# Query stacking with one DMA per tile part, and one DMA for a group's maxima, in an attention and mixture-of-experts layer

## The diff under test

The columns of Wq and the entries of bq are permuted at the start, in each tile from 32g + r to 4r + g, so that the four pairs of a tile interleave over the partitions. A tile's part is then stacked by one DMA from 128 partitions in place of four from 32: 6 a batch in place of 24. The four DMAs of a group's maxima become one. The rope table has a second layout for the permuted rows (1,024 KB in place of 512), the shuffle for queries another mask, and VectorE makes three more copies at the start, two for Wq and one for bq.

```diff
@@ constants(), rotation()
-    rope = np.zeros((P, 2, T), np.float32)
+    rope = np.zeros((P, 2, 2, T), np.float32)
     for r in range(P):
...
+        for kind, d in enumerate(((r // 4) % HD, r % HD)):
...
+def rotation(kind):
+
+    if kind == 0:
+        return [(i + 16) % 32 for i in range(32)]
@@ sync
-                    load(wq[:, :, :], Wq.rearrange("(k p) n -> p k n", p=P))
+                    load(qrot[:, 0, :].rearrange("p (k n) -> p k n", k=KD), Wq.rearrange("(k p) n -> p k n", p=P))
...
                 for part, src in ((0, qhi), (1, qhi), (2, qlo)):
-                    for g in range(4):
-                        sp.dma_start(QQ[par][32 * part:32 * part + 32, 4 * t + g, :].bitcast(F32),
-                                     src[32 * g:32 * g + 32, t, :].bitcast(F32)).then_inc(stack_in[t], 16)
+                    sp.dma_start(QQ[par][32 * part:32 * part + 32, 4 * t:4 * t + 4, :].bitcast(F32),
+                                 src[:, t, :].bitcast(F32)).then_inc(stack_in[t], 16)
...
-                for r in range(4):
-                    sp.dma_start(QQ[par][96 + r:97 + r, 2 * g:2 * g + 2, :].bitcast(F32),
-                                 mT[2 * r:2 * r + 2, :].bitcast(F32)).then_inc(m_in, 16)
+                sp.dma_start(QQ[par][96:100, 2 * g:2 * g + 2, :].bitcast(F32), mT[:, :].bitcast(F32)).then_inc(m_in, 16)
@@ vector
-                dve.stream_shuffle(qrot[:, t, :], qraw[:, t, :], ROT).then_inc(shuffled, 1)
+                dve.stream_shuffle(qrot[:, t, :], qraw[:, t, :], ROT[t // 2]).then_inc(shuffled, 1)
...
+                dve.tensor_copy(brow[E * KF:E * KF + KD, :].rearrange("a (r g) -> a r g", g=4),
+                                qrot[E * KF:E * KF + KD, 1, 0:P].rearrange("a (g r) -> a r g", g=4)).then_inc(prep, 1)
...
+                for k in range(KD):
+                    dve.tensor_copy(wq[:, k, :].rearrange("p (t r g) -> p t r g", t=2, g=4),
+                                    qrot[:, 0, D * k:D * k + D].rearrange("p (t g r) -> p t r g", t=2, g=4))\
+                       .then_inc(prep, 1)
@@ tensor
+                pe.wait_ge(prep, 9)
                 pe.transpose(M[0][:, 0:NBIAS], brow[:, :], ident[0:NBIAS, 0:NBIAS]).then_inc(bias_row, 1)
```

More of the change, by code:

```diff
@@ L63 @@
 POOL_PART = 1280
-PREP = 15
+PREP = 18
 ROUTE = 32
@@ L106, in constants @@
     cos, sin = np.cos(freqs).astype(np.float32).T, np.sin(freqs).astype(np.float32).T
-    rope = np.zeros((P, 2, T), np.float32)
+    rope = np.zeros((P, 2, 2, T), np.float32)
     for r in range(P):
[L109 to L114, removed]
+        for kind, d in enumerate(((r // 4) % HD, r % HD)):
+            if d < half:
+                rope[r, kind, 0] = cos[d]
+                rope[r, kind, 1] = -sin[d] if d < half // 2 else sin[d]
+            else:
+                rope[r, kind, 0] = 1
     return c, b, rope
-def rotation():
+def rotation(kind):
+    if kind == 0:
+        return [(i + 16) % 32 for i in range(32)]
     q = HD // 4
@@ L175, in layer @@
         KK = [[sb(f"K{p}{s}", [P, T], F32R) for s in range(2)] for p in range(2)]
-        ropes = sb("ropes", [P, 2, T])
+        ropes = sb("ropes", [P, 2, 2, T])
         wq = sb("wq", [P, KD, D])
@@ L412, in _ @@
                     load(brow[0:E * KF, :], b1.rearrange("e (k p) -> (e k) p", p=P))
-                    load(brow[E * KF:E * KF + KD, :], bq.rearrange("(k p) -> k p", p=P))
+                    load(qrot[E * KF:E * KF + KD, 1, 0:P], bq.rearrange("(k p) -> k p", p=P))
                     for at, n, bias in ((0, 6, bk), (6 * HD, 2, bv)):
@@ L416, in _ @@
                              bias.partition_broadcast(n).unsqueeze(0))
-                    load(ropes[:, :, :], rope)
+                    load(ropes[:, :, :, :], rope)
                     load(wo[:, :, :], Wo.rearrange("(k p) n -> p k n", p=P))
@@ L662, in evac_mT @@
                 if not (isinstance(n, int) and n == 0):
-                    act.wait_ge(m_in, 64 * n)
+                    act.wait_ge(m_in, 16 * n)
                 act.activation(mT[:, :], M[0][0:8, :], ACT.Copy).then_inc(mt_sb, 1)
@@ L783, in sin_one @@
                 kept, rot = qraw[0:rows, t, :], qrot[0:rows, t, :]
-                dve.tensor_tensor(kept, kept, ropes[0:rows, 0, :], ALU.mult).then_inc(cos_mul, 1)
-                dve.tensor_tensor(rot, rot, ropes[0:rows, 1, :], ALU.mult).then_inc(sin_mul, 1)
+                dve.tensor_tensor(kept, kept, ropes[0:rows, t // 2, 0, :], ALU.mult).then_inc(cos_mul, 1)
+                dve.tensor_tensor(rot, rot, ropes[0:rows, t // 2, 1, :], ALU.mult).then_inc(sin_mul, 1)
             def add_one(b, i, t, rows):
@@ L802, in split_q @@
                 if not (isinstance(b, int) and b == 0):
-                    dve.wait_ge(stack_in[t], 16 * 12 * b)
+                    dve.wait_ge(stack_in[t], 16 * 3 * b)
                 dve.tensor_copy(qhi[:, t, :], qraw[:, t, :]).then_inc(hi_s, 1)
@@ L1078, in last @@
                 route_places(b)
-            ROT = rotation()
+            ROT = [rotation(0), rotation(1)]
             steps(dve, prologue, step, last)
@@ L1275, in scores_bank @@
                 if n % (2 * UNIT_BANKS) == 0:
-                    pe.wait_ge(stack_in[n // (2 * UNIT_BANKS)], 16 * 12 * b + 16 * 12)
+                    pe.wait_ge(stack_in[n // (2 * UNIT_BANKS)], 16 * 3 * b + 16 * 3)
                 if not (isinstance(b, int) and b == 0 and n < 3):
@@ L1308, in soft_bank @@
                 if k == 0:
-                    pe.wait_ge(m_in, 64 * (GROUPS * s + g) + 64)
+                    pe.wait_ge(m_in, 16 * (GROUPS * s + g) + 16)
                 if not (isinstance(s, int) and s == 0 and n < 2):
```

## The computation

```
x = x + attention(layernorm(x))      # 8 x 512 x 256, 16 query heads of 16, one k and one v head
    q, k, v = x @ Wq + bq, x @ Wk + bk, x @ Wv + bv
    q, k = rope(q), rope(k)          # first 8 of 16 dimensions: x1 * cos + rot * sin
    att = softmax(causal(q k^T / 4))
    x += (att v) @ Wo + bo
x = x + moe(layernorm(x))            # 8 experts, two a token, 256 -> 1024 -> 256, gelu
```

## The kernel as it stood

| | us |
|---|---|
| median of 3 runs | 1271.51 (1264.03 to 1272.55) |
| the profiled execution, its own time | 1268.17 |
| its span | 1266.4 |
| TensorE busy, products | 1079.1 (85%) |
| VectorE busy | 766.1 (60%) |
| ScalarE busy | 505.3 (40%) |
| GpSimd busy | 348.2 (27%) |

### Its profile

How to read it: one execution, slowest core, us unless ns; L and a number is a source line. 1 busy time by engine, 2 the same in 40 slices (tenths; PEclk the granted TensorE clock), 3 DMA queues, 4 the chain that set the end, 5 groups by cost and what they waited for, 6 DMA issues and landing times.

```text
span 1266.4 us, 25315 instructions
## 1 busy us (share of the span) xinstructions
PE 1079.1 (85%) x7222; PEld 821.9 (65%) x7223; DVE 766.1 (60%) x1722; ACT 505.3 (40%) x971; POOL 348.2 (27%) x373
## 2 busy tenths in 40 slices
PE   3688899699788797997997339999999999999995
PEld 1455556365455564654664228888888889898995
DVE  5675756667458468574654527576666656657553
ACT  1144334234243243352444014444545444444452
POOL 2000000200201102002021354555545454545442
PEclk9598988889899889898898659999999999999998
DMA  6330110210111102101101123232324232422221
GB/s 220 106 91 7 32 54 1 52 35 24 30 37 26 32 30 52 35 20 34 35 3 34 34 86 97 43 96 36 102 34 104 62 73 36 103 36 34 37 37 15
DMA packets 51418, 65.07 MB, mean 51 GB/s; under 512 B 10592, under 2 KB 40098, under 8 KB 51092
## 3 DMA queue, kind: packets, MB, share of 16 engines
q1 hardware_dynamic: 35364, 46.30, 12.3%
q0 software_dynamic: 15984, 17.86, 8.6%
HBM read 33.91 MB, written 18.02 MB: 41 GB/s over the span
## 4 chain that ended last, share of the span: by engine, by line
PE 57%; DVE 14%; SPq 9%; issue 7%; DMA 7%; ACT 3%; DVEq 1%; POOL 1%; ACTq 0%; POOLq 0%
PE S L1525 13%; PE PV L1547 7%; PE S L1547 7%; SPq L441 5%; PE T L1302 5%; PE S L1282 5%; PE T L1237 4%; DVE nmax L829 4%; PE M L1369 3%; SPq L448 3%; DMA Q<-mT 3%; PE PV L1339 3%; PE M L1255 3%; PE M L1237 2%; DMA out<-yrow,slot_now 2%
## 5 line engine op out<-in xcount | busy, mean ns | idle before, releaser
L829 DVE TENSOR_REDUCE nmax<-S 128x1 f32<-128x384 f32 (+3 forms) x352 | 218.9, 636 | 209.9 <-PE S L1284 207.9
L632 ACT ACTIVATE prob<-T 128x512 f32<-128x512 f32 x320 | 191.3, 599 | 368.4 <-PE T L1325 364.8
L1525 PE MATMUL S<-W,xgT 128*128 x852 | 217.3, 404 | 10.2 <-DVE xgT L1173 8.2
L1282 PE MATMUL S<-K,Q 96*128 96x384 f32 (+3 forms) x512 | 197.6, 430 | 24.2 <-DVE nmax L829 13.3
L1302 PE MATMUL T<-Q,K 128*128 128x384 f32 (+3 forms) x512 | 177.7, 410 | 43.8 <-DMA Q<-mT 43.8
L730 ACT ACTIVATE hTs<-hT 128x512 fp32r<-128x512 f32 x142 | 88.6, 624 | 251.7 <-DVE hT L1201 251.7
L1525 PEld LDWEIGHTS S<-W,xgT 128*128 128x128 f32 x852 | 156.4, 190 | 45.8 <-issue 14.5
L575 POOL DMA_INDIRECT out<-yrow,slot_now x71 | 114.7, 1616 | 171.7 <-DVE yrow L1190 157.3
L1201 DVE TENSOR_TENSOR hT<-T,biasT 128x512 f32<-128x512 f32 x142 | 91.4, 684 | 116.2 <-PE T L1237 116.2
L1302 PEld LDWEIGHTS T<-Q,K 128*128 128x128 f32 x512 | 93.5, 213 | 102.6 <-issue 60.6
L509 POOL DMA_INDIRECT expert_lists<-entry,pos x64 | 65.2, 1018 | 316.6 <-DVE entry L958 299.6
(11 more groups left out here) (158 smaller groups left out, 1430.5 us busy)
## 6 DMA issues: line engine op xcount, KB each, us to landing
raw<-in_L_ffn_W SPq DMA_DIRECT2D x16, 1024.0 KB, 5.2
Q<-qhi SPq DMA_DIRECT2D x128, 64.0 KB, 2.0
xres<-in_L_attn_x SPq DMA_DIRECT2D x8, 512.0 KB, 4.5
Q<-qlo SPq DMA_DIRECT2D x64, 64.0 KB, 2.0
out<-xres SPq DMA_DIRECT2D x8, 512.0 KB, 2.9
xn_rows<-xh SPq DMA_DIRECT2D x8, 512.0 KB, 2.9
Q<-mT SPq DMA_DIRECT2D x128, 4.0 KB
xg<-xn_rows,tok_now POOLq DMA_INDIRECT x71, 2.8
```

The source lines that it names most:

```text
L632: act.activation(prob[:, k, :], TT[k % 2][:, :], ACT.Exp).then_inc(exps, 1)
L829: dve.tensor_reduce(nmax[:, qt, h:h + nh], S[n % 3][:, 0:nh * w].rearrange("p (h w) -> p h w", h=nh), AX.X, ALU.max, negate=True).then_inc ...
L1282: pe.matmul(S[n % 3][:, w * i:w * i + w], QQ[par][0:96, h // 2, P * qt:P * qt + P], KK[par][h % 2][0:96, 0:w], start=True, stop=True)
L1525: last = pe.matmul(S[c][:, :], xgT[par][rows][:, P * k:P * k + P], Wf[:, bass.ds(2 * WE * half + WE * part + F * k + 512 * c, 512)], start ...
```

## Measured

The edit saved 3.1% of the run time.

The changed kernel took 1228.76 us (1224.26 to 1233.18, 4 runs), the kernel before 1268.26 us (1264.03 to 1272.55, 4 runs): a ratio of 0.9688, 95% interval 0.9632 to 0.9744. That is 39.5 us less, inside the range that was forecast and 12 us above the 1217 us that it named. The profiled execution took 1226.91 us.

What follows compares the result with a forecast made beforehand. In attention TensorE was taken as the busiest engine, its costliest single wait being for the queries' maxima. Waits 40, clock 20 and start 2, less 8 for VectorE, made about 54 us saved: 1217 us, range 1196 to 1240.

Steps and rivals of the forecast that it cites:

- the waits: TensorE's 23 waits in attention for the queries' maxima rows, 43.8 us in total: about 40 us of them would go.
- Twelve issues become three, at about 0.6 us each: SyncE's stack copies of the second query tile: issued by 238.6 in the third batch, if an issue still costs that.
- The maxima land about 1.7 us after their issue, ahead of TensorE: Third batch: maxima issued at 240.9 are there near 243.3, before TensorE's 244.75, so its 7.23 us idle gap goes.
- The slow clock gives back about 20 us: TensorE's slowed products behind the waits in attention: an estimated 3.5 us regained in each of six batches.
- The start gains about 2 us: Before the first scores: six fewer issues save 3 to 5 us, against about 2 us for rope table and VectorE copies.
- Some 8 us come back as waits for VectorE: Attention: VectorE has more work per microsecond once the gaps go, so about 8 us of the gain is lost.
- The strongest counter-case: One 128-row copy holds SyncE's queue as long as four, maxima stay late, start grows: about 1276 us; no separate chance given.

## Looking back

### Why the prediction was right, and where its sum was off

The forecast was faster, 1217 us, between 1196 and 1240; measured were 1228.76 us, ratio 0.9688. The direction and the mechanism held, and the gain was 39.5 us where about 54 was summed. That it came within 12 us of the forecast is in part luck: the waits, the clock and the start gave about 20 us less than their terms, and the 8 us that were set aside for new waits for VectorE, which did not come, made up for a part of it.

**The main cause.** In the kernel before, the copy of a group's maxima, for which TensorE waits, stood in SyncE's program order behind the twelve issues of the next batch's stack, which nothing needed yet, most of them 0.6 us long. Seven such waits cost 36.4 us, and behind each of them the granted clock fell to 0.50 to 0.54 of full speed over the next 6.5 us, so that the products that followed took longer. Moving that one copy ahead of the stack in the kernel before, with all 24 stack copies and all four maxima copies kept, took 1217.94 us against 1272.72 (ratio by rounds 0.9582). With the maxima moved ahead in the changed kernel, where the copies are merged, it was 1215.77 us (0.959), no measurable difference. So the number of copies cost time only because it delayed the copy behind them. The change reaches three quarters of that gain by making the queue ahead short.

**"Twelve issues become three, at about 0.6 us each": right for the changed kernel.** The merged stack copies, four times as large, took 0.60 us to issue (median; one of 48 took 2.7), and the merged maxima 0.66 us. SyncE was free before ScalarE had the maxima. For the kernel before, the prediction misread its rows: 236.82 to 248.2 us for twelve issues is 0.95 us each. Ten took 0.6 us and two took 2.0 and 3.0. From the third batch on, one or two of the twelve took 1.7 to 3.0 us, in the first two batches none; the third is also the first in which GpSimd writes its lists by scattered DMAs. Whether that is the reason wasn't tried, and two issues of the first tile's stack took 1.4 and 1.3 us before any such write.

**"The maxima land about 1.7 us after their issue, ahead of TensorE": this step failed.** In the third batch TensorE could go on only 7.1 us after the end of that issue, having waited 3.91 us. The maxima's copy no longer stands behind issues but behind data: a tile's three copies are 768 KB that SyncE now hands over in 1.8 us, and the DMA engines need some 5.5 us at full share for them (88.5 to 94 us in the first batch of the trace, while GpSimd did nothing). The waits fell from 43.8 to 12.8 us, by 31 us and not by 40. Moving the maxima ahead of the stack in the changed kernel left 4.0 us of waits, at 1215.77 us, which shows that most of it was the place behind the stack. In the first batch, with only the stack's data ahead, it was 3.5 us; the longer 7.1 us fall in a batch in which GpSimd wrote its expert lists too, and with the maxima moved ahead it was still 4.5 us there. What made it longer in this batch stays open: the list writes are a candidate that no run took away.

The Trainium skill (DMA: Bandwidth & Descriptors, Queues, rings and completion order) says that each DMA engine takes a queue's descriptors in the order of its ring. The trace agrees: from the end of the maxima's issue until TensorE went on, the first batch took 3.5 us with the stack just ahead and at most 2.1 us with the maxima first, the third batch 7.1 and 4.5 us.

**"The slow clock gives back about 20 us": 11.3 us came.** The waits that remained were shorter, yet behind three of the six the clock fell as well: to 0.53, 0.62 and 0.61 in the 6.5 us behind the waits of 3.91, 3.39 and 2.34 us. So in such a batch most of the price stayed although the wait was much shorter. In the kernel before with the maxima moved ahead, TensorE's busy time fell by 19.9 us, the size that was forecast for all waits gone.

The Trainium skill (TensorE: Matmul & The Clock Gate, HAM oscillation) describes the same loop: a wait for a DMA each time round, and products that start at the lower of two clocks, 1.2 of 2.4 GHz, each time. The traces agree, with a granted clock of 0.51 and 0.53 behind two such waits, and 1.00 where the wait was 1.34 us; behind one of 1.80 us it was 0.74 over 6.5 us.

**"The start gains about 2 us": it gained nothing.** The first transposed scores began at 58.34 us, 58.14 before. The larger rope table and the copies for Wq and bq delayed the start of the projections by 2.6 us (21.08 to 23.65); the stack gave 1.0 us back, for which 3 to 5 us had been summed, and the maxima of the first group 1.4 us.

**"Some 8 us come back as waits for VectorE": they did not.** TensorE's two largest waits for VectorE inside attention's batches were 29.8 us before and 26.8 us after. In the longest wait of the kernel before no engine had computed, so with it gone all of them could move up together.

**Which half of the change.** With the merged stack alone the kernel took 1232.33 us (ratio 0.9699), with the merged maxima alone 1241.15 us (0.9807, or 0.977 without one run that lies 15 us above the others), with both 1228.76 us (0.9688). Both shorten the same wait, so the two gains do not add, and the merged maxima add nothing measurable to the merged stack.

**The strongest counter-case**, one large copy that holds the queue as long as four small ones, is half true: the issue is short, the landing is not. The slack ahead of the wait absorbed most of it.

### What to carry to other kernels

Before merging copies, look at what stands ahead of the copy that the busiest engine waits for, in the program order of the engine that issues it: moving that copy ahead of bulk that nothing needs yet gave 4.2% here with no other edit, and the change, which merges the bulk, gave 3.1%. Merging shortens the issues and not the bytes, so a small copy behind merged bulk can still be late; check its time from issue to use, not the issue alone. A wait that is shortened but not removed may keep most of its price in the slow clock behind it.

### What the runs showed of the hardware that was not expected

Merging the stack copies raised their rate little and the engines' share a lot. The windows of the changed kernel's first batch, with no other large transfer:

```profile
88.00:91.00 3.00, 3.00 (x31) 2.65 (x28) 2.18 (x5) 1.56 (x3) 0.00 (x0) 1.00 0.83 137
91.00:94.00 3.00, 3.00 (x32) 1.76 (x30) 1.96 (x4) 2.27 (x5) 0.00 (x0) 1.00 1.08 125
```

Three copies of 256 KB into 32 partitions each moved at some 125 to 137 GB/s with the DMA engines at full share; separate copies of 64 KB, one issue every 0.62 us, come to 65,536 bytes / 0.62 us = 106 GB/s. SyncE's queue moved 46.30 MB before and 46.82 MB after, but its packets took 12.3% of 1266.4 us and then 16.0% of 1224.9 us, 40 us more. What limits these copies wasn't tried.

The Trainium skill (SBUF — State Buffer, The DMA port swizzle) gives 189 GB/s for 1 MiB on 32 partitions and 328 GB/s on 128, because 32 partitions reach half of the ports; no run here compares the two, and the rate measured here, for copies of 256 KB, is below both.

What else slows SyncE's copies is open too. In the kernel before, seven issues of the second tile's stack took 1.7 to 3.0 us in place of 0.6, all in the five batches in which GpSimd writes its expert lists by scattered DMAs. In the changed kernel with the maxima ahead of the stack, TensorE went on 4.5 and 5.0 us after the end of the maxima's issue in the first two of those batches, and at most 2.1 us after it in the first batch of all, which has no such writes. Both are comparisons of batches; no run leaves the writes out.
